# One of two turned column parts of the feed-forward's second product summed by accumulating DMAs in place of VectorE

### Which function is being tuned?

```
x = x + attention(layernorm(x), ctx, mask)          # 16 heads, 77 keys
h = layernorm(x) * gamma + beta
w1 = (fc1_q - 128) * fc1_scales                     # 512 x 2048, a scale for each 128 input rows and column
y = silu(h @ w1 + fc1_bias)
w2 = (fc2_q - 128) * fc2_scales                     # 2048 x 512, a scale for each 128 input rows and column
x = x + 0.5 * (y @ w2 + fc2_bias)
```

### What does the change do?

For part c = 0, and in steps 1 to 14 of each row, ScalarE evicts z_bank[0] with its scale into one of two new buffers, z_part, and a DMA issued by GpSimd adds that to z_sum[:, 0, :]. Each such DMA waits for the landing of the one before. Ahead of each stands a one-element addition on GpSimd. TensorE may reuse z_bank[0] once ScalarE has evicted it. Steps 0 and 15 and the whole of part c = 1 stay with VectorE. ScalarE's eviction stands behind the two Silus of a step, GpSimd's DMA behind the low part of a.

```diff
--- before.py
+++ after.py
@@ -1219,6 +1219,8 @@
         y = sb("y", [P, 2, SEQ])
         a = sb("a", [P, 2, 2, SEQ], F32R)
         z_sum = sb("z_sum", [P, NS, SEQ])
+        z_part = sb("z_part", [P, 2, SEQ])
+        may_add = sb("may_add", [1, NF])
         acc = ctx.enter_context(nc.psum_tensor("acc", [P, TT, DW], F32))
         z_bank = [ctx.enter_context(nc.psum_tensor(f"z_bank{c}", [P, 512], F32)) for c in range(NS)]
 
@@ -1230,7 +1232,7 @@
         g_full, y_begun, added, a_hi, silu_done, a_lo = (
             sem(n) for n in ("g_full", "y_begun", "added", "a_hi3", "silu_done", "a_lo3"))
         acc_full, z_full, out_ready = sem("acc_full"), sem("z_full"), sem("out_ready")
-        z_summed, z_turned = sem("z_summed"), sem("z_turned")
+        z_scaled, z_added, z_summed, z_turned = (sem(n) for n in ("z_scaled", "z_added", "z_summed", "z_turned"))
         block = ctx.enter_context(nc.Block())
 
         ADDS = KT - 1
@@ -1261,6 +1263,17 @@
         def first(b):
             return isinstance(b, int) and b == 0
 
+        def by_dma(f, c):
+
+            return c == 0 and 0 < f < NF - 1
+
+        def vector_sums(b, f, c):
+
+            order = [(n, m) for n in range(NF) for m in range(NS) if not by_dma(n, m)]
+            return b * len(order) + (order.index((f, c)) + 1)
+
+        DMA_SUMS = NF - 2
+
         def back(b, f, steps):
 
             return (b, f - steps) if f >= steps else (b - 1, f - steps + NF)
@@ -1316,6 +1329,17 @@
                     pool.wait_ge(silu_done, b * NF + (f + 1))
                     nc.gpsimd.tensor_tensor(a[:, f % 2, LO, :], y[:, f % 2, :], a[:, f % 2, HI, :].bitcast(F32),
                                             ALU.subtract).then_inc(a_lo, 1)
+
+            def add_z(b, f):
+
+                if exists(b) and by_dma(f, 0):
+                    pool.wait_ge(z_scaled, b * DMA_SUMS + f)
+                    if f == 1:
+                        pool.wait_ge(z_summed, vector_sums(b, 0, 0))
+                    else:
+                        pool.wait_ge(z_added, (b * DMA_SUMS + (f - 1)) * 16)
+                    nc.gpsimd.tensor_tensor(may_add[:, f:f + 1], b1_col[0:1, 0:1], b1_col[0:1, 0:1], ALU.add)
+                    nc.gpsimd.dma_start(z_sum[:, 0, :], z_part[:, f % 2, :], accum_op=ALU.add).then_inc(z_added, 16)
 
             def start():
                 for k in range(KT):
@@ -1329,6 +1353,7 @@
                     if f == min(NEXT_ROWS):
                         head.finish_ln(pool, b + 1)
                     a_los(*back(b, f, 1))
+                    add_z(*back(b, f, 2))
                     if first(b) and f + AHEAD < NF:
                         head.code_lo(pool, f + AHEAD)
                     if first(b) and f == NF - 1:
@@ -1343,6 +1368,7 @@
 
             def end():
                 a_los(LAST, NF - 1)
+                add_z(LAST, NF - 2)
 
             run(pool, start, body, end)
 
@@ -1370,6 +1396,14 @@
                 wait(act, a_lo, n - 1)
                 nc.scalar.activation(y[:, f % 2, :], g_bank[0][:, :], ACT.Identity, scale=s1_col[:, 0, f:f + 1],
                                      bias=b1_col[:, f:f + 1]).then_inc(y_begun, 1)
+
+            def scale_z(b, f):
+
+                if exists(b) and by_dma(f, 0):
+                    act.wait_ge(z_full, (b * NF + f) * NS + 1)
+                    wait(act, z_added, (b * DMA_SUMS + (f - 2)) * 16)
+                    nc.scalar.activation(z_part[:, f % 2, :], z_bank[0][:, :], ACT.Copy,
+                                         scale=s2_col[:, 0, f:f + 1]).then_inc(z_scaled, 1)
 
             def activate(b, f):
                 if exists(b):
@@ -1394,6 +1428,7 @@
                     if late:
                         h_his(b + 1, 1 - par, NEXT_H[f - 1])
                     activate(*back(b, f, 1))
+                    scale_z(*back(b, f, 2))
                     if f in NEXT_H and NEXT_H[f] in H_EARLY:
                         scale_h(b + 1, NEXT_H[f])
                         h_his(b + 1, 1 - par, NEXT_H[f])
@@ -1404,6 +1439,7 @@
 
             def end():
                 activate(LAST, NF - 1)
+                scale_z(LAST, NF - 2)
 
             run(act, start, body, end)
 
@@ -1441,9 +1477,14 @@
                 if exists(b):
                     n = b * NF + f
                     for c in range(NS):
+                        if by_dma(f, c):
+                            continue
                         dve.wait_ge(z_full, n * NS + (c + 1))
                         if f:
-                            dve.wait_ge(z_summed, (n - 1) * NS + (c + 1))
+                            if by_dma(f - 1, c):
+                                dve.wait_ge(z_added, b * (DMA_SUMS * 16) + DMA_SUMS * 16)
+                            else:
+                                dve.wait_ge(z_summed, vector_sums(b, f - 1, c))
                             nc.vector.scalar_tensor_tensor(out=z_sum[:, c, :], in0=z_bank[c][:, :],
                                                            scalar=s2_col[:, c, f:f + 1], in1=z_sum[:, c, :],
                                                            op0=ALU.mult, op1=ALU.add).then_inc(z_summed, 1)
@@ -1576,7 +1617,11 @@
                     hi, lows = (slice(part.start + DM + c * P, part.start + DM + (c + 1) * P)
                                 for part in (CODE_HI, CODE_LO))
                     if n_is_later(b, f):
-                        pe.wait_ge(z_summed, (n - 1) * NS + (c + 1))
+                        before = back(b, f, 1)
+                        if by_dma(before[1], c):
+                            pe.wait_ge(z_scaled, before[0] * DMA_SUMS + before[1])
+                        else:
+                            pe.wait_ge(z_summed, vector_sums(*before, c))
                     nc.tensor.matmul(z_bank[c][:, :], w[f][:, hi], a[:, f % 2, HI, :], start=True, stop=False)
                     if lo:
                         nc.tensor.matmul(z_bank[c][:, :], w[f][:, lows], a[:, f % 2, HI, :], start=False, stop=False)
@@ -1590,7 +1635,7 @@
 
                 if exists(b):
                     group_used(*used, c)
-                    pe.wait_ge(z_summed, (b * NF + NF - 1) * NS + (c + 1))
+                    pe.wait_ge(z_summed, vector_sums(b, NF - 1, c))
                     for t in range(TT):
                         mm = nc.tensor.transpose(g_bank[c][:, t * P:(t + 1) * P], z_sum[:, c, t * P:(t + 1) * P],
                                                  ident[:, :])
```

### Where does the old version spend its time?

How to read it: one execution, slowest core, us unless ns; L and a number is a source line. 1 busy time by engine, 2 the same in 40 slices (tenths; PEclk the granted TensorE clock), 3 DMA queues, 4 the chain that set the end, 5 groups by cost and what they waited for, 6 DMA issues and landing times.

```text
span 2109.1 us, 35893 instructions
## 1 busy us (share of the span) xinstructions
PE 1981.1 (94%) x10836; PEld 1668.6 (79%) x10836; DVE 1767.9 (84%) x2616; ACT 1155.3 (55%) x2504; POOL 787.1 (37%) x633
## 2 busy tenths in 40 slices
PE   7779999999999999787999999999999999999998
PEld 6567888888888888576788888888888888888887
DVE  3488888888888887597889888889889898898887
ACT  3377666666766666354445544544554455455443
POOL 1023333233323333364344434434443443344342
PEclk9889999999999999899999999999999999999999
DMA  9712332322222313430110111011001101100100
GB/s 220 175 40 60 98 100 82 87 80 75 80 75 87 108 56 109 132 101 14 41 41 3 39 42 41 2 41 41 13 29 41 42 1 41 42 11 31 41 21 21
DMA packets 150677, 126.57 MB, mean 60 GB/s; under 512 B 89264, under 2 KB 106032, under 8 KB 150528
## 3 DMA queue, kind: packets, MB, share of 16 engines
q1 hardware_dynamic: 150528, 124.68, 20.1%
HBM read 81.00 MB, written 43.65 MB: 59 GB/s over the span
## 4 chain that ended last, share of the span: by engine, by line
PE 37%; DVE 11%; issue 4%; DMA 3%; ACT 1%; SPq 1%; DVEq 0%; POOL 0%; POOLq 0%; ACTq 0%
PE acc L1563 12%; PE g_bank L1546 8%; PE g_bank L1549 7%; DVE y L1436 7%; PE z_bank L1580 4%; PE z_bank L1583 4%; DVE z_sum L1447 3%; DMA x<-x_kept_dram 2%; PE g_bank L1522 1%; DMA out_x<-x 1%; ACT y L1371 1%; SPq L1274 1%; DVE stats L1076 1%; DVE x L1468 0%; DVE mv L1085 0%
## 5 line engine op out<-in xcount | busy, mean ns | idle before, releaser
L1436 DVE SCALAR_TENSOR_TENSOR y<-g_bank,s_col,y 128x512 f32<-128x512 f32 x768 | 575.0, 749 | 79.8 <-ACT y L1371 39.2
L1317 POOL TENSOR_TENSOR a<-y,a 128x512 fp32r<-128x512 f32 x256 | 331.4, 1295 | 562.1 <-ACT y L1380 562.1
L1371 ACT ACTIVATE y<-g_bank,b_col,s_col 128x512 f32<-128x512 f32 x256 | 198.9, 777 | 479.2 <-PE g_bank L1549 477.5
L1546 PE MATMUL g_bank<-hT,w 128*128 128x512 f32 x1024 | 419.1, 409 | 31.7 <-issue 17.9
L1563 PEld LDWEIGHTS acc<-w,a 128*128 128x128 f32 x3072 | 400.4, 189 | 20.9 <-POOL a L1317 0.8
L1563 PE MATMUL acc<-w,a 128*128 128x256 f32 x3072 | 412.1, 284 | 0.4 <-POOL a L1317 0.4
L1549 PE MATMUL g_bank<-hT,w 128*128 128x512 f32 x1024 | 406.7, 397 | 0.0
L1447 DVE SCALAR_TENSOR_TENSOR z_sum<-z_bank,s_col,z_sum 128x512 f32<-128x512 f32 x480 | 336.4, 742 | 21.2 <-PE z_bank L1583 19.1
L589 POOL TENSOR_TENSOR prob<-prob,inv 128x1232 f32<-128x1232 f32 x64 | 144.1, 2252 | 433.1 <-DVE inv L771 433.1
L1546 PEld LDWEIGHTS g_bank<-hT,w 128*128 128x128 f32 x1024 | 193.9, 189 | 111.4 <-DVE y L1436 30.9
L651 ACT ACTIVATE prob<-prob,neg_peak 128x77 f32<-128x77 f32 x1024 | 274.8, 355 | 2.2 <-DVE neg_peak L763 2.2
(11 more groups left out here) (103 smaller groups left out, 2693.8 us busy)
## 6 DMA issues: line engine op xcount, KB each, us to landing
x_sb<-in_x SPq DMA_DIRECT2D x16, 1024.0 KB, 5.6
res<-in_x SPq DMA_DIRECT2D x64, 256.0 KB, 3.1
x_kept_dram<-res SPq DMA_DIRECT2D x64, 256.0 KB, 2.0
x<-x_kept_dram SPq DMA_DIRECT2D x16, 1024.0 KB, 5.2
out_x<-x SPq DMA_DIRECT2D x64, 256.0 KB, 2.4
k_kept_dram<-k_out SPq DMA_DIRECT2D x32, 154.0 KB, 5.9
k_diag<-k_kept_dram SPq DMA_DIRECT2D x64, 77.0 KB, 3.2
v_kept_dram<-v_out SPq DMA_DIRECT2D x9, 512.0 KB, 2.7
```

What stands on the lines that cost most here:

```text
L1317: nc.gpsimd.tensor_tensor(a[:, f % 2, LO, :], y[:, f % 2, :], a[:, f % 2, HI, :].bitcast(F32), ALU.subtract).then_inc(a_lo, 1)
L1371: nc.scalar.activation(y[:, f % 2, :], g_bank[0][:, :], ACT.Identity, scale=s1_col[:, 0, f:f + 1], bias=b1_col[:, f:f + 1]).then_inc(y_beg ...
L1436: nc.vector.scalar_tensor_tensor(out=y[:, f % 2, :], in0=g_bank[k][:, :], scalar=s1_col[:, k, f:f + 1], in1=y[:, f % 2, :], op0=ALU.mult, ...
L1546: nc.tensor.matmul(g_bank[k][:, :], w[f][:, hi], hT[par][:, HI, k, :], start=True, stop=False)
```

### How fast was the old version?

| what | value |
|---|---|
| time, median of 3 runs | 2116.9 us (2116.14 to 2118.78) |
| profiled execution | 2111.0 us, its span 2109.1 us |
| TensorE matmul busy | 1981.1 us (94%) |
| VectorE busy | 1767.9 us (84%) |
| ScalarE busy | 1155.3 us (55%) |
| GpSimd busy | 787.1 us (37%) |
| mean busy share of the 16 DMA engines, 960 to 2109 us | 8%, 29 GB/s |
| mean granted TensorE clock | 0.984 |

### What happened to the run time?

The edit cost 3.0% of the run time.

The kernel after takes 2179.5 us (median; 2174.3 to 2182.1) beside 2116.5 us of the kernel before in the same comparison: a ratio of 1.0297, 95% interval 1.0277 to 1.0317, or 63 us more. Its profiled execution took 2174.3 us, its span is 2172.5 us, 63.4 us longer than before.

What follows compares the result with a forecast made beforehand. It took TensorE as nearly full in the feed-forward half, waiting for VectorE, 84% busy. Some 45 us of waits given back, less about 15 us lost in ScalarE's queue, made 30 us less: 2086 us, range 2050 to 2175.

Steps and rivals of the forecast that it cites:

- the relief of VectorE: Feed-forward rows: 14 of 32 z_sum operations leave VectorE, giving back some 45 us of TensorE's 54 us of waits.
- the cost in ScalarE's queue: Two steps a row: next row's h eviction stands behind the new one, 0.5 to 1 us each, about 15 us.
- kept its pace: Chained accumulating DMAs: issue, addition and landing estimated at 3.5 to 4.3 us, just under a step.
- The prediction's way to the other side: Additions 5.0 us apart make a row 79 us, not 74; about 2180 us; slower by over 0.2% had 0.35.

### Why was the prediction wrong?

It forecast 2086 us, 30 us less; the kernel took 2179.5 us, 63 us more.

**The main cause** is where ScalarE's new eviction stands in its queue: it is 39 us of the 63 with the DMAs kept (49 us without them). Beside it the DMAs cost 25 us as the kernel stands, and the relief of VectorE gave back 22.5 us, half of what was counted. ScalarE works in order. The eviction of z_bank[0] waits for a product that TensorE makes only near the end of the step, and it was put ahead of work that was ready; in one such step ScalarE stood idle for 1.76 us first, and TensorE then waited 1.06 us for ScalarE. With that one instruction moved to the end of its step the kernel took 2136.8 us, 24 us over the kernel before in place of 63. Moved only behind the eviction and rounding of the next row's h, it gave 27 us back: the wait of TensorE's matmuls for that bank, 23.5 us over 14 rows, disappeared. The rest of what the move to the end gives is in the first row of the feed-forward.

**The step that failed, one: the cost in ScalarE's queue.** The prediction had the mechanism right (the eviction of the next row's transposed h stands behind the new one, TensorE needs its bank 0.5 us after the product) and called it 0.5 to 1 us in each of two steps, 15 us in all. Over the 15 rows that prepare a next one, that estimate is 15 to 30 us; the sum took its lowest value. In the traces (from one start of ScalarE's first eviction in a step to the next) the two steps grew by 1.14 and 1.07 us a row, 31 us over rows 1 to 14. The durations were nearly at hand: two evictions of 0.78 us one after the other are 1.56 us, and with the half microsecond that the prediction allowed that leaves 1.06 us of waiting for TensorE, 32 us over 15 rows. Measured, the evictions took 0.69 and 0.77 us, and TensorE waited 1.06 us.

**Two: the first row was not looked at.** There ScalarE also splits the codes of the weights for the steps to come, and those stood behind the eviction too. VectorE and GpSimd go on from them. In the first row (890 to 1018 us after, 888 to 998 us before) the waits of the kernel after are

```profile
PEld g_bank L1587 <- DVE y L1472: 14.0, 11, 4.1
...
DVE w L1103 <- ACT w L1146: 8.8, 4, 4.2
```

and those of the kernel before

```profile
PEld g_bank L1546 <- DVE y L1436: 10.2, 10, 2.6
...
DVE w L1103 <- ACT w L1146: 0.3, 1, 0.3
```

so VectorE, which had been busy for 28.1 to 29.9 of each 30 us there up to 978 us, now waited 8.8 us for ScalarE's part of the weights, and TensorE for VectorE. The row grew from 110.5 to 130.0 us. With the eviction last it took 121.1 us, and VectorE's wait for ScalarE's part was gone. That this wait sets the row's length is not shown: without the DMAs the row took 122.1 us with the eviction at its first place (VectorE waiting 8.2 us) and 121.8 us with it last (no such wait). The remaining 11 us are there without DMAs too, but not with the eviction and all of GpSimd's work for it left out (109.5 us). They may lie in ScalarE's queue, or in GpSimd's, whose own part of the weights stands behind its wait for the eviction; that was not separated.

**Three: VectorE's relief was counted double.** The prediction took 54 us of waits of TensorE's weight loads on VectorE and had 45 us of them given back. With the 14 operations left out and nothing in their place the kernel took 22.5 us less. Over 14 rows those waits were 45.1 us before and 18.8 us with the relief alone, so less work for VectorE cured 26 us of them. The 9.8 us ahead of the transposes of the next row's h did not change at all. VectorE's own wait for the load of the next row's x did not shrink either (33.5 us before, 35.6 us with the relief alone), and its z_sum operation is queued behind it. In plain steps TensorE already kept its own pace of 4.2 us, and still does.

**Four: the accumulating DMA kept its pace, as forecast, but was not free: its effect on other transfers stood in the sum at nothing.** It lands in 3.3 us, and where each starts as soon as the one before has landed they are 3.8 us apart (1653.2 to 1657.0 us in one row; 3.5 to 4.3 us had been estimated), and its chain does not bound a plain step, which still takes 4.22 us. The Trainium skill, in "DMA: Bandwidth & Descriptors", section "Anatomy of one DMA — SWDGE (gpsimd) path", fits about 2.0 us and the bytes over 436e3 per us to a DMA issued by GpSimd. For 256 KB that is an estimate of 2.6 us from that page; the adding DMA here took 3.3 us, and never under 3.0 us, so the measurement decides. Missed was the load of 1 MB that runs at the same time as two of them: it landed in 6.0 us in place of 5.2 us, VectorE waited 51.0 us for it over 14 rows in place of 33.5 us, and since VectorE's operation on the other part's bank is queued behind that wait, TensorE stood. The timeline of the kernel after:

```profile
1655.72 0.69 DVE L1076 BATCH_NORM_STATS2 stats<-x 128x6 f32<-128x512 f32 x1 [4.47 <-DMA x<-x_kept_dram]
1656.33 0.73 DVE L1488 SCALAR_TENSOR_TENSOR z_sum<-z_bank,s_col,z_sum 128x512 f32<-128x512 f32 x1
...
1657.12 0.50 PE L1625 MATMUL z_bank<-a,w 128*128 128x512 f32 x1 [1.53 <-DVE z_sum L1488]
```

In all the DMAs cost 25 us as the kernel stands, 35 us with the eviction last. Leaving out the two of each row that meet the load gave 11.5 us of those 35 back, and brought the load back to 5.2 us. The other 23 us are not settled. Part of it lies in step 8 (5.78 us with the 12 remaining DMAs and the eviction last, 5.06 us with none), where the next row's layernorm passes through GpSimd's queue: ScalarE waited 27.5 us over 14 rows for GpSimd's scale there, and 17.5 us with no DMAs. That GpSimd's wait for the DMA chain is what delays it is argued, not tested.

**The sum, by runs:** relief of VectorE -22.5 us, the eviction on ScalarE with GpSimd's one-element additions +12 us, its place ahead of other work +49 us, the DMAs +25 us: 63 us. The terms are added in this order; with the DMAs ahead of the place they are +35 and +39 us. Against the prediction's sum of -45 and +15 us, the misses are 22.5 us on the relief, 34 us on the place, 12 us on the eviction and 25 us on the DMAs, 93 us in all. The prediction's way to the other side, additions 5.0 us apart, named 2180 us. That this is nearly the time measured is luck: plain steps stayed at 4.22 us, so the additions did not set the pace of the row.

### What carries over to other kernels?

When an instruction is put into an in-order queue, ask when what it waits for is done, and what stands behind it; an engine that is idle for half of the time can still hold up the one that bounds the kernel. The time that an engine is busy does not tell what its relief is worth, and neither does the sum of the waits for it: look at the steps in which the bounding engine waits, and whether the engine it waits for is working there or waiting itself. A DMA that fits its step still shares the engines with loads, and a load whose landing ends a wait is where that costs.

### What did the runs show of the hardware?

An accumulating DMA of 256 KB from SBUF to SBUF, issued by GpSimd, landed in 3.3 us (median of 210; 3.0 to 7.2 us), while plain ones of that size between SBUF and DRAM took 2.0 to 3.0 us (medians) from SyncE's queue; it took 0.87 us of GpSimd each, 195 us in all. 58.7 MB of them held the 16 DMA engines for 15.6% of the span, while 124.7 MB of plain transfers, many of them in small packets, held them for 20.0%. The 1 MB load of the next row's x landed in 5.2 us with none of these DMAs beside it and in 6.0 to 6.2 us with two. ScalarE's eviction of 128x512 out of PSUM took 0.69 us as Copy with a column as scale, and 0.78 us as Identity with a column as scale and one as bias.
